# A second wait of GpSimd, half way through each group's gathers, in a graph attention kernel

## What was changed

Before the fifth of the eight chunks of group g (for every g from 4 on), GpSimd now also waits until `q_copied` has reached g, which is when ScalarE has copied the queries of group g-1. The wait at the start of a group stays. The two small last groups have too few chunks for the new wait.

```diff
                     if g >= SLOTS:
                         pool.wait_ge(sum_begun[l], g - SLOTS + 1 if g < 2 * SLOTS else g - SLOTS + 2)
                     elif l == 0 and g == SLOTS - 1:
                         pool.wait_ge(npair_ready, 1)
                     for c in range(chunks_of(g)):
+                        if g >= SLOTS and c == GC // 2:
+                            pool.wait_ge(q_copied[l], g)
                         pool.indirect_dma_start(kv[:, u, c, :], None, kv_tab[l][:, :],
                                                 bass.IndirectOffsetOnAxis(ap=src_idx[:, c, at(g)], axis=0)).then_inc(kv_in[l][u], 16)
```

## What the kernel has to compute

```python
xn = layernorm(x); xp = xn + xn @ Wpos + bpos + deg * Wdeg + bdeg
q, k, v = xp @ Wq + bq, xp @ Wk + bk, xp @ Wv + bv
att = clip(sum(q[dst] * k[src], per head) / sqrt(16), -50, 50)
alpha = exp(att - m[dst]) / s[dst]            # softmax over the edges of one destination
aggr = segment_sum(v[src] * alpha, dst)
x = x + aggr @ Wo + bo
x = x + gelu(layernorm(x) @ W1 + b1) @ W2 + b2
```

## Baseline

| what | before |
|---|---|
| median of 3 runs | 2686.43 us (2678.15 to 2694.78) |
| the profiled execution: its own time, its span | 2690.21 us, 2687.9 us |
| PE busy | 1616.0 us (60%) |
| POOL (GpSimd) busy | 1593.6 us (59%) |
| DVE busy | 1451.5 us (54%) |
| ACT (ScalarE) busy | 1102.3 us (41%) |
| DMA, software queue (the gathers) | 205.10 MB, 26.0% of 16 engines' span |
| DMA, main hardware queue | 115.07 MB, 13.1% |
| mean granted TensorE clock | 0.749 of full speed |

### One profiled run, no edit

One profiled execution on the slowest core, in us unless ns is written; L12 is line 12 of the kernel. 1 busy time (PEld: TensorE's weight loads), 2 busy tenths in 40 slices (PEclk: granted clock), 3 DMA queues, 4 the chain that ended last, 5 costly groups with the idle time before them and its releaser, 6 DMA issues.

```text
span 2687.9 us, 44520 instructions
## 1 busy us (share of the span) xinstructions
PE 1616.0 (60%) x11693; PEld 1407.4 (52%) x11694; DVE 1451.5 (54%) x2484; ACT 1102.3 (41%) x1814; POOL 1593.6 (59%) x1584
## 2 busy tenths in 40 slices
PE   7556555556666766775444655555566666666645
PEld 5455455445556555664433545455455555555534
DVE  8754445445555566555453544444455655655644
ACT  3233333333545545554242333333345554545423
POOL 0545566655656666666635556565556666666763
PEclk9777677767887788777666768776778877778667
DMA  2433334433434444444423334343334444444443
GB/s 69 135 110 122 98 118 124 130 119 118 126 119 125 126 138 129 136 132 138 127 73 115 112 103 127 117 121 117 114 114 130 124 131 128 127 131 129 139 126 90
DMA packets 120301, 322.97 MB, mean 120 GB/s; under 512 B 31459, under 2 KB 43684, under 8 KB 120170
## 3 DMA queue, kind: packets, MB, share of 16 engines
q0 software_dynamic: 75072, 205.10, 26.0%
q1 hardware_dynamic: 44292, 115.07, 13.1%
q10 hardware_dynamic: 838, 1.60, 0.2%
HBM read 313.45 MB, written 9.73 MB: 120 GB/s over the span
## 4 chain that ended last, share of the span: by engine, by line
another core or an unknown queue 24%; DVE 21%; issue 18%; PE 16%; ACT 12%; DVEq 7%; ACTq 2%; DMA 0%; SPq 0%
PE ps L1345 7%; DVE dots L1092 6%; PE ps L1363 6%; DVE prod L1082 4%; ACT prod L708 3%; DVEq L390 3%; ACT dist L699 2%; DVEq L356 2%; ACT hotT L702 2%; ACT L666 1%; PE ps L1316 1%; DVE q_parts L845 1%; DVE hot L998 1%; ACTq L356 1%
## 5 line engine op out<-in xcount | busy, mean ns | idle before, releaser
L563 POOL DMA_INDIRECT kv<-kv_tab,src_idx x1564 | 1589.7, 1016 | 1066.5 <-issue 427.2
L1363 PE MATMUL ps<-msg,hot 128*128 128x136 f32 x3896 | 735.2, 358 | 368.5 <-DVE acc L993 254.0
L1345 PE MATMUL ps<-q_parts,hotT 128*128 x5844 | 557.7, 262 | 574.1 <-ACT hotT L702 308.4
L1363 PEld LDWEIGHTS ps<-msg,hot 128*128 128x128 f32 x3896 | 677.6, 259 | 428.4 <-issue 239.4
L1345 PEld LDWEIGHTS ps<-q_parts,hotT 128*128 x5844 | 474.2, 118 | 659.2 <-issue 639.7
L708 ACT ACTIVATE prod<-ps 128x1024 f32<-128x1024 f32 (+1 forms) x198 | 200.6, 1013 | 814.5 <-remote 645.3
L1082 DVE TENSOR_TENSOR prod<-kv,prod 128x1024 f32<-128x1024 f32 (+1 forms) x198 | 239.4, 1209 | 446.7 <-ACT prod L708 408.9
L998 DVE SCALAR_TENSOR_TENSOR hot<-dst_col,neg_base,ps 128x1024 f32<-128x1024 f32 (+1 forms) x246 | 311.8, 1268 | 205.6 <-issue 107.8
L1114 DVE TENSOR_TENSOR msg<-kv,ps 128x1024 f32<-128x1024 f32 (+1 forms) x198 | 238.9, 1206 | 101.5 <-issue 64.7
L699 ACT ACTIVATE dist<-dst_rows,neg_node 128x1024 bf16<-128x1024 int32 x246 | 282.0, 1146 | 24.8 <-ACT hotT L702 12.1
L702 ACT ACTIVATE hotT<-dist 128x1024 bf16 x246 | 259.9, 1057 | 43.5 <-ACT dist L699 35.7
(11 more groups left out here) (216 smaller groups left out, 982.9 us busy)
## 6 DMA issues: line engine op xcount, KB each, us to landing
dst_rows<-in_dst SPq DMA_DIRECT2D x194, 512.0 KB
kv<-kv_tab,src_idx POOLq DMA_INDIRECT x1564
kv_tab<-qkv SPq DMA_DIRECT2D x25, 128.0 KB
kv_tab<-qkv SPq DMA_DIRECT2D x3, 768.0 KB
out_tab<-z SPq DMA_DIRECT2D x24, 64.0 KB
out<-out_tab SPq DMA_DIRECT2D x1, 1498.5 KB
hot<-in_L_gnn_W SPq DMA_DIRECT2D x2, 256.0 KB
w<-in_L_gnn_W SPq DMA_DIRECT2D x2, 256.0 KB
```

The costliest lines, as they stand in the source:

```text
L563: pool.indirect_dma_start(kv[:, u, c, :], None, kv_tab[l][:, :], bass.IndirectOffsetOnAxis(ap=src_idx[:, c, at(g)], axis=0)).then_inc(kv_i ...
L1345: last = MM(qd[:, c * P:(c + 1) * P], hotT[:, bass.ds(pr % 2, 1), c * P:(c + 1) * P], q_parts[:, at(t), k * D:(k + 1) * D], start=first an ...
L1363: last = MM(agg, hot[:, u % 2, c, :], msg[:, u % 2, c, :], start=(c == 0), stop=(c == nch - 1))
```

## Measured

Change in run time: +6.7%.

The changed kernel takes 2870.28 us (median of 10 runs, 2860.29 to 2888.1) against 2691.41 us for the kernel before in the same runs: ratio 1.0672, 95% interval 1.0639 to 1.0705. It is slower by 6.7%, far outside the predicted range. The profiled execution has a span of 2879.7 us.

The account below looks back on a forecast made before the run. The prediction held that GpSimd was not the bound and DVE's query product waited mainly for ScalarE's query copy; effects summed to about zero, 2686 us. It forecast 2684 us, 8 times in 10 between 2645 and 2725.

Parts of the forecast that it names:

- GpSimd is not the bound and has 2.7 us to spare in each group: Edge stage: gathers take about 10.2 us of a 12.9 us group, GpSimd idles 2.7 us, and the pace is set elsewhere.
- the sum on the path: Whole kernel: the change's net effect on the time, put at about zero, leaving 2686 us.
- The run keeps its eight gathers and starts some 1 to 2 us later in each group: GpSimd's gathers: still runs of eight, starting at 819.02 instead of 818.28 us, some 1 to 2 us later each group.
- The held-back half lands in time, with some 5.5 us to spare: Last four chunks of a group: land from about 824 us, before DVE's product at about 829.7 us, leaving some 5.5 us.
- The strongest way to slower is that products wait for the late half, 2736 us: Groups faster than 10 us: products wait 1 us in every fourth of 198 groups, 50 us; slower by over 1%: 0.24.
- DMA traffic moved against the index loads may shift the time by 0.5% either way: DMA queues: gathers moved against the index loads and other engines' fetches may shift the time some 0.5% either way.

## Looking back

### Why the prediction was wrong

**The main cause.** In this kernel GpSimd's gathers lie in series with the rest of the loop, though hardly any wait is put down to them. While gathers are under way, the semaphores that PE raises when its matmuls are through (its counts) rise late: ScalarE's query copy comes only as the run of eight gathers (some 10.5 us) has ended, in a turn of the changed kernel at 830.97 us, 1.5 us after GpSimd's last gather instruction and 7.5 us after the recorded end of the matmuls that it needs. In the trace the last packet of that run's gathers ended at 830.89 us, and PE's count for the copy, whose matmuls are recorded as ended at 823.45 us, came at 830.95 us. With the gathers taken out of the kernel before, the same copy started 0.04 us after its matmuls in a turn read at 705.53 us, and the time fell from 2687 to 2012 us. A turn of the loop (one group of edges) is thus a run of gathers plus the time until the next run may start. The new wait lengthened that second part: the run was released by the start of PE's sum, and is now released by the end of ScalarE's copy. In the stretch in which finished node tiles go through the feed-forward network between the edge work (the copies of the 37th to the 88th group), four Gelus, two copies and a table load stand ahead of the query copy in every second group; in one such group the sum began at 815.38 us and GpSimd only at 818.81 us. Measured from the start of the copy, the runs of the first layer's stretch begin 3.4 us later than before in these groups and 1.0 us later in the others (medians), 2.2 us on average; over 51 groups that is 112 us, and the stretch grew from 649.5 to 755.0 us. Waiting for the start of PE's sum instead of the copy, with half of the gathers still issued a group later, gave the old time back (ratio 1.0025, interval 0.9997 to 1.0052).

Step by step:

- *GpSimd is not the bound and has 2.7 us to spare in each group.* This is the step that failed, and with it the sum on the path, which was put at about zero. The 526.8 us for which GpSimd waited for PE's sums and for a releaser that is not named were not slack but the return path of a loop in which GpSimd's run takes part. The argument went by the names of the waits: the query product's idle time was put down to ScalarE's copy, and nothing to the gathers. But the idle time before that copy, 645.3 us, was put down to "remote", a releaser that the records do not name; that was not followed up. With the gathers taken out, 618.5 us of it are gone.
- *The run keeps its eight gathers and starts some 1 to 2 us later in each group.* This held in kind: 45 of 50 runs in each layer's stretch with feed-forward work still have eight gathers. The size was read from one turn whose rows give only 0.7 us (819.02 against 818.28 us), a group without Gelus ahead of the copy; measured in the first layer it is 1.0 us in such groups and 3.4 us in the others, so that the range of 1 to 2 us lies near the truth partly by luck. GpSimd's stops grew by 86.5 us over 51 groups, 1.7 us a group. What was wrong is the price: the forecast put it at about zero, and the stretch became 105 us longer.
- *The held-back half lands in time, with some 5.5 us to spare.* This held in the main: DVE's product waited for gathers 14 times, 37.5 us in all, about as long as with the wait on PE's sum (35.9 us), which cost nothing; and holding back only two chunks instead of four did not help (2890 us). (Four chunks of 1.3 us are 5.2 us and not 5.1, which changes nothing.)
- *The strongest way to slower is that products wait for the late half, 2736 us.* That way to slower had the side right and the mechanism not: the same half, as late by a group but released by the sum, costs nothing, and the loss was more than three times the 50 us named.
- *DMA traffic moved against the index loads may shift the time by 0.5% either way.* Leaving those loads out of the changed kernel left 2891 us, in one run; they are not what cost the time.

A smaller part of the loss is in the gathers' own time, 1630.5 against 1589.7 us busy: a run now begins as DVE's product begins, and its first gather takes 1.88 us in place of 0.95 us (818.81 and 832.26 us). A run of eight in the first layer's stretch grew from 10.4 to 10.6 us (medians). PE's busy time grew by 34.5 us at a lower mean granted clock (0.721 of full speed against 0.749). With the wait on the sum the clock was 0.754 again, so it goes with the stops; that it adds nothing of its own was not tested, but the later starts of the runs alone account for the stretch.

From a layer's first query copy to that of the 37th group the changed kernel was 14 to 16 us faster in the profiled executions, and 12 to 14 us of this lie before the fifth copy. There the first layer's trace shows the new wait cutting a run of eight gathers (144.3 to 155.0 us, the next copy at 156.7) down to four (145.0 to 150.8 us), after which two copies, at 151.8 and 158.9 us, passed before the next run. That fits the same mechanism, but no run tested it. What in the chip holds PE's counts back while gathers are under way stays open too: no run separated the issuing on GpSimd from the transfers. Nor is it shown whether the count alone is late or the work as well. In the kernel before, the last four of a group's 48 query matmuls began at 826.13, 827.56, 828.98 and 829.69 us, with PE idle between them and no releaser named, so PE's work itself can be held up during a run.

The Trainium skill, page "Perfetto Trace Analysis", section "Tensor Engine Instruction (MATMUL, LD_WEIGHTS)", says that a matmul's reported end is an estimate and that its count is pushed only when PSUM has acknowledged the writes. The trace fits that: the matmuls recorded as ended at 823.45 us had their count at 830.95 us, and such a record is no proof that the work was through.

### What to carry to other kernels

Idle time of an engine is slack only if nothing that follows its work closes the loop; an unnamed releaser that ends a large idle time (here 645 us before the query copies) has to be resolved, by taking the suspect (here the gathers) out once, before the engine that does the suspect's work (here GpSimd) is called free. A wait added to an engine of such a loop should be for the earliest event of the turn that serves (here the start of PE's sum), not for a later one behind other work of a third engine: paced on the sum the kernel's median was 0.25% off, with an interval that includes no change, paced on the copy 6.7%. Where a forecast says that a run starts some us later and that it does not matter, that delay times the number of turns is a price to put into the range: here 2.2 us times 51 groups, 112 us, against 105 us measured in the first layer's stretch with feed-forward work.

### What the runs showed of the hardware that was not expected

PE's counts reach other engines late while indirect gathers are in flight: in the stretches with feed-forward work the query copy started 4.9 and 5.3 us (medians of the two layers, start of the copy less the end of the last query matmul ahead of it) after its matmuls in the kernel before, 7.1 and 7.3 us after the change, 1.6 and 1.1 us without the gathers. In the kernel before the copy started 0.7 and 0.9 us after the end of the last gather issued ahead of it (medians of the same stretches), about as the gathers land. Loads of 512 KB from the hardware queue alone did not do this: in the kernel without gathers they ran on, 960 of 962 counts came within 0.1 us of the matmul's recorded end, and the unnamed wait before the copies fell from 645.3 us to a single one of 26.8 us.

A gather that begins while DVE's product of two SBUF operands (1.22 us) runs takes up to twice as long, and one that is already running as the product begins does not. Of 1564 gathers in the trace after, 167 took over 1.3 us (1.82 us in the mean, median of all 0.95 us), and 160 of these overlap that product, all of them begun within it. Gathers begun in the product's first 0.3 us took 1.88 us (median of 140), those begun 0.3 to 0.6 us into it 1.58 us (11), 0.6 to 0.9 us into it 1.28 us (20) and later 0.95 us (19); all 50 that were running as it began took about 0.95 us. The Trainium skill, page "GPSIMD Engine Reference", section "1. Specifications", says that GpSimd's SBUF interfaces are shared with VectorE and contend with DVE instructions that have two SBUF inputs; the trace agrees for gathers that begin within the product, with 1.88 us against 0.95 us.
